# Self attention's maxima added by ones and diagonal blocks instead of turned rows

### Which function is being tuned?

```python
attn_w = jax.nn.softmax(jnp.einsum('bqhd,bkhd->bhqk', q, k) * scale, axis=-1)   # q, k, v: (8, 56, 16, 8)
out = jnp.einsum('bhqk,bkhd->bqhd', attn_w, v)
```

### What was edited?

The row of maxima is gone, with its seven turning products, ScalarE's two copies and the one-row products. VectorE instead multiplies the 128 x 128 identity in fp16 by each of the seven columns of `sa_nmax` (now fp32), which gives seven diagonal blocks, 128 x 896 in fp16. TensorE adds `ones` (128 x 128) times these blocks as a fourth product to each half of the scores. The blocks (`shift`) share their memory with cross attention's `qdst`. The copy of the sums moves from VectorE to ScalarE.

```diff
@@ -195,10 +195,14 @@
         q3 = sb("q3", [96, NST, NT], F16)
         mask16 = sb("mask16", [P, NH, NQ], F16)
         mask3 = sb("mask3", [96, HG, NQ], F16)
-        qdst = [sb(f"qdst{e}", [PK, NST, HG, NQ], F16) for e in range(2)]
+        spread = [sb(f"spread{e}", [P, NST, HG, NQ], F16) for e in range(2)]
+        qdst = [t[0:PK, :, :, :] for t in spread]
+        shift = [t[:, :, :, :].rearrange("p j h q -> p (j h q)").rearrange("p (u c) -> p u c", c=P) for t in spread]
         partmax = sb("partmax", [P, U * CH])
         nmax = sb("nmax", [P, U], F16)
         ident16 = sb("ident16", [P, P], F16)
+        ones16 = sb("ones16", [P, P], F16)
+        sa_nmax = sb("sa_nmax", [P, U])
         probT = sb("probT", [KP, PTS, HQ])
         osums = sb("osums", [P, NBLK, NT])
 
@@ -282,8 +286,8 @@
 
         sa_q_sum, sa_k_sum, sa_v_sum, sa_turned, sa_high, sa_low, sa_ones, sa_v_ready = map(sem, (
             "sa_q_sum", "sa_k_sum", "sa_v_sum", "sa_turned", "sa_high", "sa_low", "sa_ones", "sa_v_ready"))
-        sa_qsh, sa_qsl, sa_vpair, sa_m, sa_max, sa_t, sa_row, sa_s, sa_shift, sa_exp, sa_av, sa_o = map(sem, (
-            "sa_qsh", "sa_qsl", "sa_vpair", "sa_m", "sa_max", "sa_t", "sa_row", "sa_s", "sa_shift", "sa_exp", "sa_av", "sa_o"))
+        sa_qsh, sa_qsl, sa_vpair, sa_m, sa_max, sa_shift, sa_s, sa_exp, sa_av, sa_o = map(sem, (
+            "sa_qsh", "sa_qsl", "sa_vpair", "sa_m", "sa_max", "sa_shift", "sa_s", "sa_exp", "sa_av", "sa_o"))
         o_total, o_inverse, o_whole, o_biased, o_sum = map(sem, ("o_total", "o_inverse", "o_whole", "o_biased", "o_sum"))
 
         ctx_split, kv_split, ones_ready = map(sem, ("ctx_split", "kv_split", "ones_ready"))
@@ -579,6 +583,8 @@
             def self_max(n):
 
                 pe.wait_ge(sa_qsh, n.count(1, 1))
+                if n.base % NB > 1:
+                    pe.wait_ge(sa_max, n.count(1))
                 rows = qsh[n.parity][:, :, :].rearrange("p h q -> p (h q)")
                 for u in range(U):
                     last = mm(ps[:, 5, u * NQ:(u + 1) * NQ], rows[:, u * P:(u + 1) * P], khs[:, n.tokens()], start=True, stop=True)
@@ -598,31 +604,13 @@
                               start=False, stop=True, skip_group_check=True)
                 last.then_inc(sa_av, 1)
 
-            def self_turn(n):
-
-                pe.wait_ge(sa_max, n.count(1, 1))
-                if n.base % NB:
-                    pe.wait_ge(sa_row, n.count(2))
-                for half in range(2):
-                    for u in range(4 * half, min(U, 4 * half + 4)):
-                        last = mm(ps[96:97, 6 + half, (u % 4) * P:(u % 4 + 1) * P], nmax[:, u:u + 1], ident16[:], start=True, stop=True)
-                    last.then_inc(sa_t, 1)
-
-            def self_shift(n):
-
-                e = n.parity
-                pe.wait_ge(sa_row, n.count(2, 2))
-                row = qdst[e][96:97, :, :, :].rearrange("p j h q -> p (j h q)")
-                for half in range(2):
-                    last = mm(ps[:, 2 * e + half, 0:2 * GQ], kst[0][96:97, 0, 0:P], row[:, half * 2 * GQ:(half + 1) * 2 * GQ], start=False, stop=True)
-                last.then_inc(sa_shift, 1)
-
             def self_scores(n):
 
                 e = n.parity
                 at = n.tokens()
                 keys = slice(at.start, at.start + P)
                 high, low = [q[e][:, :, :].rearrange("p h q -> p (h q)") for q in (qsh, qsl)]
+                down = shift[e][:, :, :].rearrange("p u c -> p (u c)")
                 for half in range(2):
                     cols = slice(half * 2 * GQ, (half + 1) * 2 * GQ)
                     out = ps[:, 2 * e + half, 0:2 * GQ]
@@ -630,16 +618,16 @@
                     mm(out, kls[:, keys], high[:, cols], start=False, stop=False)
                     if half == 0:
                         pe.wait_ge(sa_qsl, n.count(1, 1))
-                    last = mm(out, khs[:, keys], low[:, cols], start=False, stop=False)
+                    mm(out, khs[:, keys], low[:, cols], start=False, stop=False)
+                    if half == 0:
+                        pe.wait_ge(sa_shift, n.count(1, 1))
+                    last = mm(out, ones16[:], down[:, cols], start=False, stop=True)
                 last.then_inc(sa_s, 1)
 
             def self_batch(n):
 
                 at = n.base % NB
                 self_scores(n)
-                if at < NB - 1:
-                    self_turn(n.plus(1))
-                self_shift(n)
                 if at:
                     self_sum(n.plus(-1))
                 if at < NB - 2:
@@ -653,7 +641,7 @@
                 pe.wait_ge(sa_low, 2 * (a + 1))
                 pe.wait_ge(sa_v_ready, 2 * (a + 1))
                 self_max(n)
-                self_turn(n)
+                pe.wait_ge(sa_max, n.count(1, 1))
                 self_max(n.plus(1))
                 for i in range(NB):
                     self_batch(n.plus(i))
@@ -1013,28 +1001,26 @@
                     heads = vself[:, 4 * half:4 * half + 4, 0:NH * VC].rearrange("p t (h c) -> p t h c", c=VC)
                     A(heads[:, :, :, 0:DH], ps[0:NQ, 5 + half, :].rearrange("p (t h c) -> p t h c", t=4, c=DH), ACT.Copy).then_inc(sa_v_ready, 1)
 
-            def self_row(n):
-
-                row = qdst[n.parity][96:97, :, :, :].rearrange("p j h q -> p (j h q)")
-                for half in range(2):
-                    act.wait_ge(sa_t, n.count(2, half + 1))
-                    cols = slice(4 * half * P, min(HQ, 4 * half * P + 4 * P))
-                    A(row[:, cols], ps[96:97, 6 + half, 0:cols.stop - cols.start], ACT.Copy).then_inc(sa_row, 1)
-
             def self_exp(n):
 
                 e = n.parity
-                act.wait_ge(sa_shift, n.count(1, 1))
+                act.wait_ge(sa_s, n.count(1, 2))
+                if n.base >= 2:
+                    act.wait_ge(sa_av, n.count(1))
                 A(probT[0:NQ, e, :].rearrange("p (s c) -> p s c", s=2), ps[0:NQ, 2 * e:2 * e + 2, 0:2 * GQ], ACT.Exp, scale=SCALE).then_inc(sa_exp, 1)
+
+            def copy_sums(n):
+                act.wait_ge(sa_av, n.count(1, 2))
+                A(osums[:, :, n.tokens()], ps[:, 4, 0:NBLK * NQ].rearrange("p (c q) -> p c q", q=NQ), ACT.Copy).then_inc(sa_o, 1)
 
             def self_attention(layer):
                 n = Batch(NB * (layer - 1))
                 project_self(layer)
-                self_row(n)
                 for i in range(NB):
-                    if i < NB - 1:
-                        self_row(n.plus(i + 1))
                     self_exp(n.plus(i))
+                    if i:
+                        copy_sums(n.plus(i - 1))
+                copy_sums(n.plus(NB - 1))
                 first_keys(layer, 1)
 
             def take_keys(layer, n, i):
@@ -1313,13 +1299,15 @@
 
             def self_max(n):
                 dve.wait_ge(sa_m, n.count(1, 1))
-                if n.base % NB:
-                    dve.wait_ge(sa_t, n.count(2))
-                nc.vector.tensor_reduce(nmax[:], ps[:, 5, 0:U * NQ].rearrange("p (u k) -> p u k", k=NQ), AX.X, ALU.max, negate=True).then_inc(sa_max, 1)
-
-            def copy_sums(n):
-                dve.wait_ge(sa_av, n.count(1, 2))
-                nc.vector.tensor_copy(osums[:, :, n.tokens()], ps[:, 4, 0:NBLK * NQ].rearrange("p (c q) -> p c q", q=NQ)).then_inc(sa_o, 1)
+                if n.base:
+                    dve.wait_ge(sa_shift, n.count(1))
+                nc.vector.tensor_reduce(sa_nmax[:], ps[:, 5, 0:U * NQ].rearrange("p (u k) -> p u k", k=NQ), AX.X, ALU.max, negate=True).then_inc(sa_max, 1)
+                dve.wait_ge(sa_max, n.count(1, 1))
+                if n.base % NB > 1:
+                    dve.wait_ge(sa_s, n.count(1))
+                for u in range(U):
+                    last = ts(shift[n.parity][:, u, :], ident16[:], sa_nmax[:, u:u + 1], None, ALU.mult)
+                last.then_inc(sa_shift, 1)
 
             def self_batch(n):
 
@@ -1327,9 +1315,6 @@
                 if at < NB - 2:
                     dve.wait_ge(sa_s, n.count(1, 2))
                     spread_self(n.plus(2))
-                if at:
-                    copy_sums(n.plus(-1))
-                if at < NB - 2:
                     self_max(n.plus(2))
 
             def self_attention(layer):
@@ -1342,7 +1327,6 @@
                 self_max(n.plus(1))
                 for i in range(NB):
                     self_batch(n.plus(i))
-                copy_sums(n.plus(NB - 1))
                 first_keys(layer, 1, [0])
                 whole = slice(0, NT)
                 gate = mod[:, 2, :] if layer == 3 else None
@@ -1502,6 +1486,7 @@
             pool.wait_ge(small_loaded, 48)
 
             nc.gpsimd.tensor_copy(ident16[:], c("ident"))
+            nc.gpsimd.memset(ones16[:], 1.0)
             holds = []
 
             def hold():
```

### Where does the old version spend its time?

The page is one execution under the profiler, slowest core; times in us unless marked ns, Lnnn a source line. Parts: engine busy times, 40 slices in busy tenths (PEclk is TensorE's granted clock), DMA queues, the critical chain, the costliest instruction groups (busy, mean ns, idle before and its releaser), DMA issues.

```text
span 1010.4 us, 22957 instructions
## 1 busy us (share of the span) xinstructions
PE 866.1 (86%) x9792; PEld 531.6 (53%) x9792; DVE 619.7 (61%) x1155; ACT 480.5 (48%) x682; POOL 466.8 (46%) x352
## 2 busy tenths in 40 slices
PE   3776778797799999998897999999889789999996
PEld 1445444443266666664442666666544246666663
DVE  5767637666867777642557666666344576666642
ACT  1243533251155555564442566666454236666652
POOL 4624224464637777730335266563124135666400
PEclk9767778999699999999897899999998969999997
DMA  5555434010202222250102043225210112232200
GB/s 166 224 150 162 135 117 169 10 37 1 76 2 77 79 77 52 52 194 28 47 1 76 6 102 95 78 48 174 63 47 1 46 32 78 78 79 68 69 6 10
DMA packets 33165, 76.14 MB, mean 75 GB/s; under 512 B 5576, under 2 KB 17960, under 8 KB 32424
## 3 DMA queue, kind: packets, MB, share of 16 engines
q1 hardware_dynamic: 31912, 68.53, 24.1%
q0 software_dynamic: 1152, 6.14, 1.6%
HBM read 40.64 MB, written 6.37 MB: 47 GB/s over the span
## 4 chain that ended last, share of the span: by engine, by line
PE 57%; DVE 31%; ACT 4%; DMA 4%; issue 3%; DVEq 0%; SPq 0%
DVE partmax L1376 17%; PE ps L772 9%; PE ps L433 6%; PE ps L761 5%; PE ps L729 4%; PE ps L435 4%; PE ps L434 4%; DMA val<-in_ctxN 4%; PE ps L776 3%; PE ps L789 2%; PE ps L556 2%; PE ps L874 2%; PE ps L736 1%; PE ps L608 1%; PE ps L617 1%
## 5 line engine op out<-in xcount | busy, mean ns | idle before, releaser
L1376 DVE TENSOR_REDUCE partmax<-ps 128x1 f32<-128x500 f32 x504 | 305.6, 669 | 94.7 <-PE ps L729 94.5
L1075 ACT ACTIVATE probT<-ps 125x896 f32<-125x896 f32 x288 | 249.1, 915 | 172.5 <-PE ps L761 172.3
L729 PE MATMUL ps<-kh,qsh 64*128 64x500 f16 (+1 forms) x504 | 151.7, 407 | 13.5 <-DVE partmax L1376 13.0
L761 PE MATMUL ps<-qdst,kst 97*125 97x224 f16 x1152 | 139.3, 264 | 3.8 <-issue 3.5
L761 PEld LDWEIGHTS ps<-qdst,kst 97*125 97x125 f16 x1152 | 122.5, 139 | 24.4 <-issue 10.6
L772 PE MATMUL ps<-probT,val 125*32 125x168 f32 x2304 | 129.5, 313 | 0.4
L729 PEld LDWEIGHTS ps<-kh,qsh 64*128 64x128 f16 (+1 forms) x504 | 38.1, 94 | 94.6 <-DVE partmax L1376 56.1
L776 PE MATMUL ps<-probT,val 125*32 125x56 f32 x2304 | 85.7, 213 | 0.0
L1627 POOL TENSOR_TENSOR qsl<-mask,ql 128x896 f16<-128x896 f16 x24 | 45.4, 1890 | 81.1 <-ACT probT L1014 81.1
L776 PEld LDWEIGHTS ps<-probT,val 125*32 125x32 f32 x2304 | 78.4, 110 | 7.1
L1599 POOL CAST kh<-krot 128x500 f16<-128x500 f32 x36 | 21.6, 601 | 119.8 <-ACT krot L1051 119.8
(11 more groups left out here) (274 smaller groups left out, 1518.2 us busy)
## 6 DMA issues: line engine op xcount, KB each, us to landing
ctx<-in_ctxT SPq DMA_DIRECT2D x24, 750.0 KB, 5.3
kst<-kh SPq DMA_DIRECT2D x192, 93.8 KB, 2.2
kst<-kl SPq DMA_DIRECT2D x96, 93.8 KB, 2.2
val<-in_ctxN SPq DMA_DIRECT2D x8, 750.0 KB
normed_context<-ropek POOLq DMA_DIRECT2D x8, 750.0 KB, 4.5
ctx<-normed_context SPq DMA_DIRECT2D x8, 750.0 KB, 4.4
wb<-in_w SPq DMA_DIRECT2D x1, 2053.5 KB, 15.6
wa<-in_w SPq DMA_DIRECT2D x1, 1932.0 KB, 11.2
```

Source lines behind the costliest of these rows:

```text
L729: mm(ps[:, ring(r), 0:NC], rows, kh[n.parity][dims, chunk * NC:(chunk + 1) * NC], start=True, stop=True).then_inc(m_sum, 1)
L761: last = mm(ps[0:KP, 2 * (kt % 2) + j // 2, (j % 2) * GQ:(j % 2 + 1) * GQ], kst[e][:, j, kt * KP:(kt + 1) * KP], qdst[e][:, j, :, :].rearr ...
L1075: A(probT[:, kt % PTS, :].rearrange("p (s c) -> p s c", s=2), ps[0:KP, 2 * (kt % 2):2 * (kt % 2) + 2, 0:2 * GQ], ACT.Exp, scale=SCALE).the ...
L1376: nc.vector.tensor_reduce(partmax[:, u * CH + chunk:u * CH + chunk + 1], ps[:, 8 - RING + r % RING, 0:NC], AX.X, ALU.max).then_inc(m_read, 1)
```

### How long did it take before?

| | before |
|---|---|
| time, median of 3 runs | 1006.39 us (1002.49 to 1013.16) |
| profiled execution, its own time | 1012.21 us |
| its span, first to last instruction | 1010.4 us |
| mean granted TensorE clock | 0.917 of full speed |
| PE busy | 866.1 us (86%) |
| DVE busy | 619.7 us (61%) |
| ACT busy | 480.5 us (48%) |
| POOL busy | 466.8 us (46%) |

### Faster or slower?

Run time went up by 2.5%.

| | before | after |
|---|---|---|
| time, median | 1006.07 us (4 runs) | 1033.80 us (4 runs, 1030.55 to 1037.29) |
| ratio, 95% interval | | 1.0254 [1.0213, 1.0295] |
| profiled execution, its own time | 1012.21 us | 1037.29 us |
| its span | 1010.4 us | 1035.4 us |
| PE, DVE busy | 866.1, 619.7 us | 865.2, 655.6 us |

TensorE lost 168 turning products and is busy as long as before; VectorE gained 36 us.

A forecast was written before the change was run, and what follows sets the result against it. TensorE alone bounded steady self attention; with the change, VectorE and GpSimd excluding each other would. Batches +14 us, openings +3, half-clock batches -5: net +12 us, likeliest 1018 us, 8 in 10 between 998 and 1038.

The forecast's parts named there:

- VectorE's serial loop: Layer 3's self attention, undisturbed: qsh, products of the maxima, reduction and multiplications take 2.5 us a batch, no shorter than TensorE's new 2.4 us.
- The exclusion: Self attention: VectorE's fp16 operations from SBUF to SBUF seem to wait for whole GpSimd operations; qsl occupies GpSimd 1.87 us per batch.
- the price of a disturbed batch: Self attention batches where VectorE and GpSimd exclude each other: at least 3.4 us, with gaps 3.5, against 2.90; +14 us over 24.
- The openings: Before each layer's first scores the diagonal blocks also wait for the two opening qsl: about 1 us a layer, +3 us.
- the 5 us that batches at the half clock were to give back: Self attention batches at TensorE's half clock, where TensorE has more to shed, give back about 5 us.

### Why was the prediction right in direction and less than half in size?

The main cause: VectorE's fp16 operations from SBUF to SBUF and GpSimd's operations do not run at the same time, and the change gives VectorE 1.23 us more of such work in each batch just when GpSimd spends 1.87 us on qsl. With qsl cut to one of 16 heads in all batches, the kernel with the change took 997.8 us and the one without it 997.4 us; with the whole qsl they took 1033.8 and 1006.1 us. So the loss of 27.7 us needs the long qsl.

- That the kernel would gain little although TensorE loses 0.48 us of turning products in each batch was right: VectorE's serial loop (qsh, products of the maxima, reduction, multiplications) becomes the limit. With qsl cut to one head in all batches, a step from one batch's copy of the sums to the next took 2.81 us with the change and 2.90 without. The loop had been put at 2.5 us, with 0.9 us for the seven multiplications, which measured 1.23.
- The exclusion was right: qsh, which had waited for qsl before the change (3.43 us for 0.62), was the sign that any new VectorE work of this kind would wait too. A group of multiplications took 4.0 to 4.3 us where it met two qsl and 1.23 us alone. The Trainium skill states such a rule in "SBUF — State Buffer", section "SBUF: two separate sides": GpSimd and a VectorE operation in a two-port mode, or one with two inputs from SBUF where the GpSimd operation reads SBUF, share a pair of ports under an exclusive lock, and the one that comes second is blocked for the whole instruction. This case's traces agree that one waits for the other's whole instruction, with 0.62 against 3.43 us for the same qsh. The prediction took that qsh to have met one qsl. GpSimd's operations around it, in the kernel before, show more:

```profile
754.50 1.87 POOL L1627 TENSOR_TENSOR qsl<-mask,ql 128x896 f16<-128x896 f16 x1
...
756.32 0.32 POOL L1632 COPY probT<-probT 56x168 f32<-56x168 f32 x1
```

  The qsh started at 755.53 us and ended at 758.96: behind the rest of this qsl, behind the copy, and behind the next qsl (756.61 to 758.48), although both of these started later than it did. Alone it would have been done by 756.15, before the qsl with which it had been read as colliding. So the double wait stood in the profile before the change.
- The step that failed is the price of a disturbed batch, "at least 1.87 + 0.63 + 0.9 = 3.4 us, with gaps 3.5". It counts one wait. VectorE waits twice: behind the running qsl, and then, because that wait put it off, behind the next qsl, which GpSimd starts, after a short copy, as soon as the sums of the batch are done. Steps, from one batch's copy of the sums to the next, alternate between 2.6 to 3.2 and 5.6 to 6.9 us; the mean over the five after each layer's first copy is 4.29 us against 3.09 before. That is 1.20 us in each of 15 steps, 18.0 us, where 0.6 us in each of 24 batches, 14 us, had been forecast. Neither one multiplication instead of seven (1033.5 us) nor multiplications that read PSUM and do not wait themselves (1036.2 us) changed it: the second wait then fell on qsh, which took 2.58 and 2.31 us.
- The openings, up to a layer's first copy of the sums, were put at +3 us and measured +4.0 us: the first group of multiplications waits for both opening qsl (4.21 us in layer 1). By layer it was +2.5, +0.5 and +1.1 us, as the openings before already held a qsh of 2.6 to 3.4 us; with qsl cut to one head in all batches an opening of the changed kernel fell from 13.1 to 13.5 us to 8.7 to 9.0.
- A second term failed, as large in the sum: the 5 us that batches at the half clock were to give back did not come. TensorE now idles for VectorE (3.2 us before 784.72 us, for one qsh), and its granted clock in the three stages fell. The windows of the three stages, before and then after (us, length, busy us of each engine with counts, granted clock, DMA share, GB/s):

```profile
201.00:230.50 29.50, 25.70 (x307) 13.54 (x308) 17.06 (x25) 15.84 (x26) 17.64 (x16) 0.94 0.16 37
488.50:521.50 33.00, 28.29 (x317) 14.68 (x316) 17.32 (x25) 16.21 (x26) 17.15 (x16) 0.90 0.08 20
751.00:783.50 32.50, 27.79 (x313) 14.39 (x312) 17.02 (x25) 16.06 (x26) 17.16 (x16) 0.89 0.08 19
```

```profile
199.00:238.00 39.00, 26.07 (x251) 12.22 (x252) 29.73 (x73) 10.35 (x18) 18.25 (x16) 0.78 0.10 23
499.00:537.50 38.50, 25.46 (x259) 12.53 (x257) 28.77 (x73) 10.54 (x18) 17.93 (x16) 0.87 0.07 16
765.00:805.00 40.00, 27.27 (x264) 13.35 (x263) 29.70 (x74) 10.90 (x19) 17.73 (x16) 0.83 0.08 18
```

The clock went from 0.94, 0.90, 0.89 to 0.78, 0.87, 0.83 (the eighth number), so that TensorE with fewer products is busy nearly as long, 78.8 us against 81.8. Part of this lies on the chain of waits: after the idle stretch that ends at 784.72 us the granted clock was 0.50, and the eight score products of the next batch took 2.69 us of the chain (785.07 to 787.76), where eight at 0.19 us, the full clock's pace, make 1.5. What the clock costs without the waits was not tested; with qsl cut to one head in all batches the changed kernel's granted clock in the three stages was 0.94, 1.00 and 1.00. VectorE's busy time rose from 51.4 to 88.2 us, where 24 undisturbed groups of 1.23 us make 29.5 us and the moved copies took 24 x 0.39 = 9.4 us away; the other 17 us are additional time waited inside operations.

In the sum, 1018 us had been forecast, +14 for the batches, +3 for the openings and -5 for the clock, +12 in all. The medians differ by 27.7 us and the spans of the profiles by 25.0, of which 22.0 lie in self attention (18.0 steps, 4.0 openings, the clock's part within them). The remaining 3 us lie in the other stages, whose length varied by 7 us between the profiles of this case, and no run assigned them.

What stays open: the copy of the sums was not moved alone. With qsl cut to one head in all batches all parts of the change together made a difference of 0.4 us, so without the collisions it costs next to nothing; whether it matters beside them is not shown.

### What carries over to other kernels?

An operation that takes 0.62 us in one batch and 3.43 us in another, with the same shape, can be waiting inside itself. The timeline of the other engine tells for how many of its operations it waits; work of the same kind added to that engine can wait as well, and has to be priced by when the other engine works, not by its undisturbed length. A wait that puts an engine off can make it miss its next slot too, so the price of a collision is to be taken from the loop (here 5.6 to 6.9 us in every second step instead of 2.9), not from one collision. Before moving work from TensorE to VectorE, look at what GpSimd does in that stretch.

### What did the runs show of the hardware that was not expected?

A short gap between two GpSimd operations lets VectorE's work through only in part: with 0.4 us between them (781.20 to 781.60 in the changed kernel) the first of the seven multiplications, which had waited 1.14 us, and the next three of 0.24 us each came through; the fifth took 2.15 us and waited out the copy and the second qsl. The exclusion works both ways: GpSimd's copy, 0.32 us alone, took 1.18 us while the single large multiplication ran, and qsl took 2.31 to 2.36 us for 1.87 where it started during a qsh. VectorE's multiplications that read their tensor from PSUM were free of it: all 168 took 340 to 353 ns, beside qsl or not.
